# Expert stage with the down projection of one expert inside the gate/up product of the next, and 96-row transposes for the second slot tile

## The chip, the core and the metric

The kernel runs on one core of one Trainium2 chip. The metric is the device time of one execution in microseconds (us), lower is better. TensorE (PE in the profile; PEld is its weight load), VectorE (DVE), ScalarE (ACT), GpSimd (POOL) and the DMA queue of SyncE (SP) each follow a program of their own, and they meet at semaphores.

## What is computed

2048 tokens of width 512 pass a gated cross-attention feed-forward (four experts chosen by token id) and then a mixture of 64 experts with shared weights. The change touches only the 64-expert part. The core of the reference, with T = 2048 tokens, E = 64 experts, capacity C = 192 slots, inner width M = 352, H = 512:

```python
topk_w, topk_i = top_k(masked softmax scores, 6)
slot = flat * C + minimum(pos, C - 1)          # pos: rank of the token within its expert
buf = zeros((E * C, H)).at[slot].set(x[tok]).reshape(E, C, H)
g = einsum('ech,emh->ecm', buf, Wg)
u = einsum('ech,emh->ecm', buf, Wu)
out = einsum('ecm,ehm->ech', silu(g) * u, Wd).reshape(E * C, H)
y = sum(out[slot].reshape(T, K, H) * topk_w[..., None], axis=1)
x = x + tanh(g_ffn) * (y + shared)
```

## The kernel before, in words

Stage A computes the four-expert part. Stage B1 computes the router logits, stage B2 (eight groups of 256 tokens, `stepB`) the shared feed-forward. Stage C (`stepC`, one call per expert, 64 of them) is the expert stage, and it is most of the time. A last stage adds the overflow slot of each expert.

Products are done in float32r with each operand split into a high part (rounded) and a low part (the rest): hi*hi + hi*lo + lo*hi. So each weight chunk, each turned x and each activation passes ACT (a copy, the high part) and DVE (a subtraction, the low part) before PE may read it.

One expert, e, in the kernel before:

- **Loads.** SP loads gate/up weights (1408 KB, `wgu`, line 398) and down weights (512 and 192 KB, `wdA`, `wdB`, lines 401 and 402) into `raw`, which has two halves, one per parity of e. A load waits until DVE has read the half for expert e - 2. SP also stores the last row of each expert (`store_last`, line 432).
- **Rows.** POOL gathers the rows of the 192 slots as a tile of 128 and a tile of 64 into `xg` (`gather_rows`, line 545), and adds the results into `out` by indirect DMA (`add_rows`, line 554); before the adds of an expert it waits until those of the expert before have landed (`s_add`). In its loop it issues the gathers of e + 2 and then the adds of e.
- **Weights.** ACT copies seven chunks (`hi_w`, line 678: four of 128x704, then three of 512 columns), DVE subtracts (`lo_w`, line 1184). One pair of semaphores, `s_whi` and `s_wlo`, counts all seven.
- **PE, in this order** (`stepC`, lines 1521 to 1561): gate and up of expert e for inner tiles m = 0, 1, 2 (128, 128 and 96 wide), each 8 pairs of matmuls, one against the 384 columns of x high and low (line 1533) and one of the low weights against the 192 high columns (line 1535); then the eight transposes of x for e + 1 (`turn_x`, line 1475), alternating 128x128 and 64x64; then down of expert e, five matmuls of 512 columns for each m (lines 1551 and 1554) into banks 4 and 5.
- **Between gate/up and down**, for each m: ACT copies the part of x low (`keep_x_lo`, 700), DVE adds (`gu_sum`, 1214), ACT does silu (706), DVE multiplies (`gated`, 1221), ACT copies the high part (712), DVE subtracts the low part (`lo_act`, 1225 and 1227). PE's down waits for this with `s_alo`, m by m.
- **Out.** ACT scales both parts of the down result (738, 740), DVE adds the second half of the 64-row tile (1248), then POOL adds the rows.
- PSUM: gate/up results alternate between banks 6-7 and 2-3 (`cbank`), so PE may start an m once `gu_sum` of the m two before is done (`s_cg`); turned x is in banks 0 and 1, down in 4 and 5.

The order of the work of ACT and DVE inside an expert is written out by hand in their `stepC`. The loop over experts is unrolled by two, for the parity.

```python
                for k in range(KH):
                    for c, n in enumerate(ROWS):
                        o = (k % 2) * CAP + c * CA
                        last = nc.tensor.transpose(PS[:, k // 2, o:o + n], xg[0:n, par, c, k * P:(k + 1) * P], ident[0:n, 0:n])
```

Of the kernel before, what the change touches and what calls it, by code (L numbers as in the profile page):

```python
# [49 lines left out]
SLOTS = (slice(0, CA), slice(CA, CAP))  # L50
# [26 lines left out]
def build(nc, x, tid, ctxT, g_x, g_f, gateT, wgu, wdA, wdB, sgu, sdA, sdB, out):  # L77
# [6 lines left out]
    with ctx:  # L84
# [51 lines left out]
        def region(start):  # L136
            at = [start]

            def alloc(name, shape, dt):
# [160 lines left out]
        s_whi, s_wlo = sem("w_hi"), sem("w_lo")  # L300
# [17 lines left out]
        W_CHUNKS = [(k * 2 * M, 2 * M, P) for k in range(KH)] + \  # L318
                   [(WGU + i * H, H, MT[i]) for i in range(3)]
# [28 lines left out]
        def _(sp):  # L348
# [44 lines left out]
            def load_w(e, par):  # L393

                first_two = isinstance(e, int) and e < 2
                wait_apart(sp, s_wlo, 0 if first_two else 7 * (e - 2) + KH)
# [3 lines left out]
                wait_apart(sp, s_wlo, 0 if first_two else 7 * (e - 1))  # L400
                sp.dma_start(raw[:, o + WGU:o + WGU + 2 * H], wdA[bass.ds(e, 1)].rearrange("o p n -> (o p) n")).then_inc(s_rawd[par], 16)
                sp.dma_start(raw[0:MT[2], o + WGU + 2 * H:o + WE], wdB[bass.ds(e, 1)].rearrange("o p n -> (o p) n")).then_inc(s_rawd[par], 16)

            for g in range(NGRP - 2):
# [8 lines left out]
                if g in (4, 5):  # L415

                    sp.wait_ge(s_over, 1)
                    load_w(g - 4, g - 4)
# [14 lines left out]
            for e in (2, 3):  # L433
                load_w(e, e % 2)
            store_last(0, 0)
# [17 lines left out]
        def _(pool):  # L453
# [104 lines left out]
            pool.memset(xg[CB:P, :, 1, H:RW], 0.0).then_inc(s_xz, 1)  # L558
# [22 lines left out]
        def _(act):  # L581
# [92 lines left out]
            def hi_w(e, par, k):  # L674
                lo, n, r = W_CHUNKS[k]
                if k == KH:
                    act.wait_ge(s_rawd[par], (e - par) * 16 + 32)
                nc.scalar.activation(w_part(par, 0, lo, n, r), raw[0:r, par * WE + lo:par * WE + lo + n], ACT.Copy).then_inc(s_whi, 1)  # L678

            def wait_w(e, par):  # L680
                act.wait_ge(s_raw[par], (e - par) * 8 + 16)
                if not isinstance(e, int) or e > 1:
                    act.wait_ge(s_cd, 2 * (e - 1))

            def hi_x(e, par, b_):
                act.wait_ge(s_tx, e + 1)
                if not isinstance(e, int) or e > 1:
                    act.wait_ge(s_cgu, 3 * (e - 1))
                nc.scalar.activation(xT[:, par, 2 * b_:2 * b_ + 2, 0, :],
                                     PS[:, b_, 0:2 * CAP].rearrange("p (k n) -> p k n", k=2), ACT.Copy).then_inc(s_xhi, 1)  # L690

            def stepC(e, par, more):
                if more:
                    wait_w(e + 1, 1 - par)
                    hi_w(e + 1, 1 - par, 0)
                def keep_x_lo(m):

                    act.wait_ge(s_cgu, 3 * e + m + 1)
                    at_least(act, s_cg, 3 * e + m - 2 if not isinstance(e, int) or e > 0 else 0)
                    nc.scalar.activation(xlC[0:MT[m], m, :, :], PS[0:MT[m], cbank(par, m), CAP:2 * CAP],  # L700
                                         ACT.Copy).then_inc(s_cxlc, 1)

                def silu(m):
                    act.wait_ge(s_cg, 3 * e + m + 1)
                    at_least(act, s_cac, 3 * e + m - 2 if not isinstance(e, int) or e > 0 else 0)
                    nc.scalar.activation(suC[0:MT[m], m, :], guC[0:MT[m], m, 0, :], ACT.Silu).then_inc(s_csu, 1)  # L706

                def hi_act(m):
                    act.wait_ge(s_cac, 3 * e + m + 1)
                    if not isinstance(e, int) or e > 1:  # L710
                        act.wait_ge(s_cd, 2 * (e - 1))
                    nc.scalar.activation(actC[0:MT[m], par, m, 0:CAP], acC[0:MT[m], m, :], ACT.Copy).then_inc(s_ahi, 1)  # L712
                keep_x_lo(0)
                if more:
                    hi_w(e + 1, 1 - par, 1)
                silu(0)
                hi_act(0)
                keep_x_lo(1)
                if more:
                    hi_w(e + 1, 1 - par, 2)  # L720
                silu(1)
                keep_x_lo(2)
                hi_act(1)
                if more:
                    hi_x(e + 1, 1 - par, 0)
                silu(2)
                if more:
                    hi_x(e + 1, 1 - par, 1)
                hi_act(2)
                if more:  # L730
                    for k in range(3, 7):
                        hi_w(e + 1, 1 - par, k)
                act.wait_ge(s_wc, e + 1)
                if not isinstance(e, int) or e > 1:
# [7 lines left out]

            act.wait_ge(s_gu, 6 * NGRP)
            wait_w(0, 0)
            for k in range(KH):
                hi_w(0, 0, k)
            hi_x(0, 0, 0)
            hi_x(0, 0, 1)
            act.wait_ge(s_dn, NTOK)
            for k in range(KH, len(W_CHUNKS)):  # L750
                hi_w(0, 0, k)
            stepC(0, 0, True)
            stepC(1, 1, True)
            with act.Fori(0, E // 2 - 2) as it:
                stepC(2 * it + 2, 0, True)
                stepC(2 * it + 3, 1, True)
# [871 lines left out]
```

## Time and profile before

| | |
|---|---|
| median of 3 runs | 1238.57 us (1237.19 to 1239.38) |
| the profiled execution: its own time | 1237.37 us |
| its span, first to last instruction | 1235.7 us |
| mean granted TensorE clock | 0.983 |
| PE busy | 1172.9 us, 95% |
| PEld / DVE / ACT / POOL busy | 82% / 74% / 59% / 42% |
| instructions | 24677 |
| mean DMA rate | 194 GB/s |

The span is cut into stages by reading where lines start: the last `stepB` ends and the experts begin near 424 us, the experts end near 1197 us, and the rest is the last stage. A share of busy time is a mean over the whole span, so the stage has to be asked for by its window.

### The profile page before, as it was taken

What the parts mean: (1) busy time and instruction counts of PE and PEld (TensorE: products, weight loads), DVE (VectorE), ACT (ScalarE), POOL (GpSimd) and SP (SyncE); (2) the same over time, 40 slices, a digit from 0 to 9 for tenths busy, and PEclk for the clock granted to TensorE, in tenths of its full rate; (3) what the DMA queues carried; (4) which work ended last, traced back from release to release, by engine and by line L of the source; (5) the groups of instructions that cost most, each with busy time, mean ns of one, the idle gap of its engine ahead of it and who ended that gap; (6) DMA issues with size and microseconds to landing.
All of it is one profiled execution on the core that took longest, in us unless ns stands there. A gap on an engine that the chain in (4) does not pass through costs nothing.

```text
span 1235.7 us, 24677 instructions
## 1 busy us (share of the span) xinstructions
PE 1172.9 (95%) x7030; PEld 1014.6 (82%) x7031; DVE 917.1 (74%) x2066; ACT 734.7 (59%) x1499; POOL 522.8 (42%) x458
## 2 busy tenths in 40 slices
PE   4999989999996999999999999999999999999982
PEld 4788757999996988888888888888888888888871
DVE  7777645762222588888888888888888888888861
ACT  3222243212221487877878787877878787877851
POOL 4444210027776134444443534444443535444433
PEclk8999989999998999999999999999999999999997
DMA  4553250114453378787878878787887878787837
GB/s 168 160 179 121 86 208 1 51 53 136 143 185 74 99 236 263 237 260 236 245 247 238 259 229 261 239 255 246 246 247 238 260 234 262 238 260 242 248 46 136
DMA packets 70451, 240.06 MB, mean 194 GB/s; under 512 B 13263, under 2 KB 15503, under 8 KB 61518
## 3 DMA queue, kind: packets, MB, share of 16 engines
q1 hardware_dynamic: 38382, 169.60, 41.0%
q0 software_dynamic: 32032, 70.01, 22.8%
q8 instruction: 18, 0.29, 0.1%
q14 instruction: 19, 0.16, 0.0%
HBM read 193.25 MB, written 48.46 MB: 196 GB/s over the span
## 4 chain that ended last, share of the span: by engine, by line
PE 82%; POOL 8%; issue 4%; DVE 2%; DMA 2%; ACT 1%; SPq 0%; POOLq 0%; DVEq 0%; ACTq 0%
PE PS L1533 23%; PE PS L1551 12%; PE PS L1535 11%; PE PS L1475 9%; POOL slot_token L535 7%; PE PS L1554 7%; PE PS L1282 5%; PE PS L1284 4%; PE PS L1283 4%; PE PS L1429 2%; PE PS L1388 1%; PE PS L1339 1%; PE PS L1312 1%; DMA rows<-x_rows 1%; PE PS L1380 1%
## 5 line engine op out<-in xcount | busy, mean ns | idle before, releaser
L1533 PE MATMUL PS<-xT,parts 128*128 128x384 f32 (+1 forms) x1536 | 432.1, 352 | 0.0
L1535 PE MATMUL PS<-xT,parts 128*128 128x192 f32 (+1 forms) x1536 | 386.0, 251 | 0.0
L554 POOL DMA_INDIRECT out<-ot,tokc x128 | 201.0, 1571 | 394.0 <-ACT ot L738 346.1
L1184 DVE TENSOR_TENSOR parts<-raw,parts 128x704 fp32r<-128x704 f32 (+2 forms) x448 | 336.2, 796 | 0.3 <-ACT parts L678 0.3
L678 ACT ACTIVATE parts<-raw 128x704 fp32r<-128x704 f32 (+2 forms) x448 | 299.9, 711 | 5.4 <-PE PS L1429 5.4
L1533 PEld LDWEIGHTS PS<-xT,parts 128*128 128x128 f32 (+1 forms) x1536 | 274.7, 179 | 8.8
L1535 PEld LDWEIGHTS PS<-xT,parts 128*128 128x128 f32 (+1 forms) x1536 | 278.6, 181 | 2.8
L1551 PE MATMUL PS<-parts,actC 128*128 128x512 f32 (+1 forms) x576 | 175.1, 412 | 0.3 <-DVE actC L1227 0.3
L545 POOL DMA_INDIRECT xg<-token_rows,gtok x128 | 144.1, 1126 | 68.1 <-issue 38.5
L535 POOL DMA_INDIRECT slot_token<-tok_id,slot_of x96 | 96.6, 1007 | 137.9 <-DVE slot_of L1110 109.0
L1551 PEld LDWEIGHTS PS<-parts,actC 128*128 128x128 f32 (+1 forms) x576 | 98.1, 188 | 33.0 <-DVE actC L1227 14.8
L1554 PE MATMUL PS<-parts,actC 128*128 128x512 f32 (+1 forms) x384 | 119.2, 391 | 0.0
L1475 PE MATMUL PS<-ident,xg 128*128 128x128 f32 (+1 forms) x512 | 118.6, 292 | 0.0
L1221 DVE TENSOR_TENSOR acC<-guC,suC 128x192 f32<-128x192 f32 (+1 forms) x192 | 70.7, 368 | 55.2 <-ACT suC L706 55.1
L1282 PE MATMUL PS<-hTg,parts 128*128 128x256 f32 (+1 forms) x384 | 109.5, 285 | 0.4 <-DVE acB L1158 0.4
L1284 PE MATMUL PS<-hTg,parts 128*128 128x256 f32 (+1 forms) x384 | 108.9, 284 | 0.0
L1283 PE MATMUL PS<-hTg,parts 128*128 128x256 f32 (+1 forms) x384 | 108.9, 283 | 0.0
L1214 DVE TENSOR_TENSOR guC<-PS,xlC 128x384 f32<-128x384 f32 (+1 forms) x192 | 106.3, 554 | 3.0 <-ACT xlC L700 0.8
L1475 PEld LDWEIGHTS PS<-ident,xg 128*128 128x128 f32 (+1 forms) x512 | 69.6, 136 | 46.8 <-issue 0.2
L706 ACT ACTIVATE suC<-guC 128x192 f32<-128x192 f32 (+1 forms) x192 | 69.1, 360 | 55.3 <-DVE guC L1214 52.3
L712 ACT ACTIVATE actC<-acC 128x192 fp32r<-128x192 f32 (+1 forms) x192 | 70.0, 364 | 52.3 <-DVE acC L1221 46.5
L700 ACT ACTIVATE xlC<-PS 128x384 f32<-128x384 f32 (+1 forms) x192 | 91.8, 478 | 15.1 <-PE PS L1535 15.1
(215 smaller groups left out, 1686.3 us busy)
## 6 DMA issues: line engine op xcount, KB each, us to landing
raw<-wgu SPq DMA_DIRECT2D x64, 1408.0 KB, 6.1
raw<-wdA SPq DMA_DIRECT2D x64, 512.0 KB, 6.3
raw<-wdB SPq DMA_DIRECT2D x64, 192.0 KB, 7.9
xrow<-x_rows SPq DMA_DIRECT2D x8, 1024.0 KB, 6.3
token_rows<-rows SPq DMA_DIRECT2D x4, 1152.0 KB, 13.0
raw<-ctxT SPq DMA_DIRECT2D x4, 1024.0 KB, 9.9
out<-xrow SPq DMA_DIRECT2D x8, 512.0 KB, 2.8
out<-fb POOLq DMA_DIRECT2D x8, 512.0 KB, 12.2
```

Source lines behind the costliest of these rows:

```text
L535: pool.indirect_dma_start(slot_token, bass.IndirectOffsetOnAxis(ap=slot_of[:, i, k:k + 1], axis=0), tok_id[:, i:i + 1], None, bounds_check ...
L554: pool.indirect_dma_start(out, bass.IndirectOffsetOnAxis(ap=tokc[0:n, c, e:e + 1], axis=0), ot[0:n, par, c, :], None, bounds_check=T - 1, ...
L678: nc.scalar.activation(w_part(par, 0, lo, n, r), raw[0:r, par * WE + lo:par * WE + lo + n], ACT.Copy).then_inc(s_whi, 1)
L1184: v.tensor_tensor(w_part(par, 1, lo, n, r), raw[0:r, par * WE + lo:par * WE + lo + n], w_part(par, 0, lo, n, r).bitcast(F32), ALU.subtract ...
L1282: mm(dst, ah, bh, start=(n == 0), stop=False)
L1283: mm(dst, ah, bl, start=False, stop=False)
L1284: last = mm(dst, al, bh, start=False, stop=(n == len(terms) - 1))
L1475: last = nc.tensor.transpose(PS[:, k // 2, o:o + n], xg[0:n, par, c, k * P:(k + 1) * P], ident[0:n, 0:n])
L1533: mm(PS[0:r, b0 + u, 0:2 * CAP], w_part(par, 0, lo, r), xT[:, par, k, :, :].rearrange("p t n -> p (t n)"), start=(k == 0), stop=False)
L1535: last = mm(PS[0:r, b0 + u, 0:CAP], w_part(par, 1, lo, r), xT[:, par, k, 0, :], start=False, stop=(k == KH - 1))
L1551: first = mm(PS[:, 4, :], actC[0:r, par, m, pa * 2 * CA:pa * 2 * CA + CA], w[pb], start=(m == 0 and pa == pb), stop=(m == 2 and pa == 1))
L1554: rest = mm(PS[:, 5, :], actC[0:r, par, m, CA:2 * CA], w[pb], start=(m == 0 and pb == 0), stop=(m == 2 and pb == 1))
```

## The change

Cut to its core. Each engine's `stepC` gets the arguments `back` (there is an expert before) and `more` (there is one after).

```diff
-SLOTS = (slice(0, CA), slice(CA, CAP))
+TB = 96
+XW = CA + TB
@@ turn_x
+                    pe.wait_ge(s_xz, 1)
                 for k in range(KH):
-                    for c, n in enumerate(ROWS):
-                        o = (k % 2) * CAP + c * CA
+                    for c, n in enumerate((CA, TB)):
+                        o = (k % 2) * XW + c * CA
                         last = nc.tensor.transpose(PS[:, k // 2, o:o + n], xg[0:n, par, c, k * P:(k + 1) * P], ident[0:n, 0:n])
@@ PE
+            def stepC(e, par, back=True, more=True):
+                expert_gate_up(e, par, 0)
+                if more:
+                    turn_x(e + 1, 1 - par)
+                if back:
+                    expert_down(e - 1, 1 - par)
+                expert_gate_up(e, par, 1)
+                expert_gate_up(e, par, 2)
@@ GpSimd
-            pool.memset(xg[CB:P, :, 1, H:RW], 0.0).then_inc(s_xz, 1)
+            pool.memset(xg[CB:P, :, 1, :], 0.0).then_inc(s_xz, 1)
...
                 if e + 2 < E:
                     gather_rows(e + 2)
-                add_rows(e)
+                if e > 0:
+                    add_rows(e - 1)
+            add_rows(E - 1)
@@ SyncE: the waits of the loads, and their order in the loop
+            def load_gu(e, par):
+                wait_apart(sp, s_wglo, 0 if isinstance(e, int) and e < 2 else KH * (e - 1))
...
+            def load_d(e, par):
+                wait_apart(sp, s_wdlo, 0 if isinstance(e, int) and e < 2 else 3 * (e - 1))
...
                 for p in range(2):
-                    load_w(2 * it + 4 + p, p)
-                    store_last(2 * it + 1 + p, 1 - p)
+                    load_gu(2 * it + 4 + p, p)
+                    store_last(2 * it + p, p)
+                    load_d(2 * it + 3 + p, 1 - p)
@@ ScalarE, q = 1 - par (the waits of back and more left out)
+                keep_x_lo(e - 1, q, 2)
+                hi_act(e - 1, q, 1)
+                hi_gu(e + 1, q, 0)
+                silu(e - 1, 2)
+                hi_gu(e + 1, q, 1)
+                hi_act(e - 1, q, 2)
+                keep_x_lo(e, par, 0)
+                hi_gu(e + 1, q, 2)
+                silu(e, 0)
+                hi_gu(e + 1, q, 3)
+                hi_act(e, par, 0)
+                hi_x(e + 1, q, 0)
+                hi_x(e + 1, q, 1)
+                hi_d(e, par, 0)
+                rows_out(e - 1, q)
+                hi_d(e, par, 1)
+                keep_x_lo(e, par, 1)
+                hi_d(e, par, 2)
+                silu(e, 1)
@@ VectorE, q = 1 - par
+                weights_of(e, par)
+                gu_sum(e - 1, q, 2)
+                lo_act(e - 1, q, 1)
+                lo_gu(e + 1, q, 0)
+                gated(e - 1, 2)
+                lo_gu(e + 1, q, 1)
+                lo_act(e - 1, q, 2)
+                gu_sum(e, par, 0)
+                lo_gu(e + 1, q, 2)
+                gated(e, 0)
+                lo_gu(e + 1, q, 3)
+                lo_act(e, par, 0)
+                lo_x(e + 1, q, 0)
+                lo_x(e + 1, q, 1)
+                lo_d(e, par, 0)
+                rest_out(e - 1, q)
+                lo_d(e, par, 1)
+                gu_sum(e, par, 1)
+                lo_d(e, par, 2)
+                gated(e, 1)
```

The old `hi_w`/`lo_w` over seven chunks become `hi_gu`/`lo_gu` (four chunks, semaphores `s_wghi`, `s_wglo`) and `hi_d`/`lo_d` (three, `s_wdhi`, `s_wdlo`). `expert_down` waits for `s_wdlo`, for the outputs of the expert before to have left banks 4 and 5, and m by m for `s_alo`, as before. `hi_x` and `lo_x` read 192 of each 224 columns. The 32 extra rows that a 96-row transpose reads are cleared once by the wider `memset`; the columns they make in PSUM are not read. The first four experts and the last two stand outside the loops. Everything ahead of stage C and behind it is unchanged.

## Rows read from the trace of the kernel before

**Rows 1.** The page: busy time by engine, and the chain that ended last.

```profile
PE 1172.9 (95%) x7030; PEld 1014.6 (82%) x7031; DVE 917.1 (74%) x2066; ACT 734.7 (59%) x1499; POOL 522.8 (42%) x458
...
PE 82%; POOL 8%; issue 4%; DVE 2%; DMA 2%; ACT 1%; SPq 0%; POOLq 0%; DVEq 0%; ACTq 0%
```

**Rows 2.** Windows, 62 experts: busy us of each engine, clock, DMA share, GB/s.

```profile
431.06:1180.57 749.51, 749.51 (x4405) 645.56 (x4403) 654.15 (x1426) 596.45 (x1240) 332.12 (x247) 1.00 0.80 245
```

**Rows 3.** The transposes of line 1475: durations min/median/max in ns, first and last start.

```profile
L1475 PE MATMUL PS<-ident,xg x512: 270/271/328, 414.3 to 1182.2; 128*128 128x128 f32 x86, 64*128 64x64 f32 x85
```

**Rows 4.** Timeline of PE, one expert: start us, us, instructions merged by line.

```profile
805.81 1.85 PE L1475 MATMUL PS<-ident,xg 128*128 128x128 f32 x8
807.59 0.97 PE L1551 MATMUL PS<-parts,actC 128*128 128x512 f32 x3
808.40 0.62 PE L1554 MATMUL PS<-parts,actC 128*128 128x512 f32 x2
808.86 0.85 PE L1551 MATMUL PS<-parts,actC 128*128 128x512 f32 x3
...
810.00 0.93 PE L1551 MATMUL PS<-parts,actC 96*128 96x512 f32 x3
...
811.22 0.34 PE L1533 MATMUL PS<-xT,parts 128*128 128x384 f32 x1
...
817.90 1.85 PE L1475 MATMUL PS<-ident,xg 128*128 128x128 f32 x8
```

**Rows 5.** Timeline of PE, narrow windows: the transposes from one on, by form.

```profile
818.57 1.19 PE L1475 MATMUL PS<-ident,xg 64*128 64x64 f32 x5
...
818.77 0.99 PE L1475 MATMUL PS<-ident,xg 128*128 128x128 f32 x4
...
819.03 0.73 PE L1475 MATMUL PS<-ident,xg 64*128 64x64 f32 x3
```

**Rows 6.** Timeline of PE, stages B1 and B2: runs of transposes of one form.

```profile
184.96 0.46 PE L1396 MATMUL PS<-ident,lgT 64*128 64x64 f32 x4
...
376.24 1.04 PE L1408 MATMUL PS<-ident,xrow 128*128 128x128 f32 x8
377.03 0.94 PE L1429 MATMUL PS<-parts,actB 128*128 128x512 f32 x3
```

**Rows 7.** Waits in total: us, times, longest.

```profile
DVE acC L1221 <- ACT suC L706: 55.1, 128, 0.4
...
PEld PS L1551 <- DVE actC L1227: 14.8, 65, 0.8
```

**Rows 8.** Timeline of DVE and ACT around the end of a down product.

```profile
811.60 0.67 ACT L738 ACTIVATE ot<-PS,wcol 128x512 f32<-128x512 f32 x1
...
812.16 0.67 ACT L740 ACTIVATE ot<-PS,wcol 64x512 f32<-64x512 f32 x1
...
813.34 0.75 DVE L1248 SCALAR_TENSOR_TENSOR ot<-PS,wcol,ot 64x512 f32<-64x512 f32 x1
...
813.77 0.49 ACT L700 ACTIVATE xlC<-PS 128x384 f32<-128x384 f32 x1 [0.25 <-PE PS L1535]
...
815.06 0.56 DVE L1214 TENSOR_TENSOR guC<-PS,xlC 128x384 f32<-128x384 f32 x1
```

**Rows 9.** DMA, 620 to 1180 us: KB each, median us from issue to landing.

```profile
raw<-wgu SPq DMA_DIRECT2D x45, 1408.0 KB, 6.1
...
out<-ot,tokc POOLq DMA_INDIRECT x94, 8.0
xg<-token_rows,gtok POOLq DMA_INDIRECT x92, 5.8
```

**Rows 10.** Timeline of POOL ahead of the first gather.

```profile
394.88 0.20 POOL L558 MEMSET xg<- 64x128 f32 x1
399.82 1.05 POOL L545 DMA_INDIRECT xg<-token_rows,gtok  x1 [4.74 <-DVE gtok L1130]
```

**Rows 11.** Timeline of PE, last expert.

```profile
1192.65 0.88 PE L1551 MATMUL PS<-parts,actC 128*128 128x512 f32 x3
...
1195.61 0.96 PE L1551 MATMUL PS<-parts,actC 96*128 96x512 f32 x3
...
1196.87 5.08 PE L1291 MATMUL PS<-ident 128*128 128x128 f32 x44
```

More of the change, by code:

```diff
@@ L671, in _, with later @@
             stepB(NGRP - 1, 1, False)
-            def hi_w(e, par, k):
-                lo, n, r = W_CHUNKS[k]
-                if k == KH:
-                    act.wait_ge(s_rawd[par], (e - par) * 16 + 32)
[L678 to L683, printed above, removed]
+            def later(e, n=0):
+                return not isinstance(e, int) or e > n
@@ L685, in hi_x @@
             def hi_x(e, par, b_):
                 act.wait_ge(s_tx, e + 1)
-                if not isinstance(e, int) or e > 1:
+                if later(e, 1):
                     act.wait_ge(s_cgu, 3 * (e - 1))
                 nc.scalar.activation(xT[:, par, 2 * b_:2 * b_ + 2, 0, :],
[L690 to L732, printed above, removed]
@@ new lines, in hi_x, with keep_x_lo @@
+                                     PS[:, b_, 0:2 * XW].rearrange("p (k n) -> p k n", k=2)[:, :, 0:CAP],
+                                     ACT.Copy).then_inc(s_xhi, 1)
+            def keep_x_lo(e, par, m):
+                act.wait_ge(s_cgu, 3 * e + m + 1)
+                if later(e):
+                    act.wait_ge(s_cg, 3 * e + m - 2)
+                nc.scalar.activation(xlC[0:MT[m], m, :, :], PS[0:MT[m], cbank(par, m), CAP:2 * CAP],
+                                     ACT.Copy).then_inc(s_cxlc, 1)
@@ new lines, in silu, with hi_act @@
+            def silu(e, m):
+                act.wait_ge(s_cg, 3 * e + m + 1)
+                if later(e):
+                    act.wait_ge(s_cac, 3 * e + m - 2)
+                nc.scalar.activation(suC[0:MT[m], m, :], guC[0:MT[m], m, 0, :], ACT.Silu).then_inc(s_csu, 1)
+            def hi_act(e, par, m):
+                act.wait_ge(s_cac, 3 * e + m + 1)
+                if later(e, 1):
+                    act.wait_ge(s_cd, 2 * (e - 1))
+                nc.scalar.activation(actC[0:MT[m], par, m, 0:CAP], acC[0:MT[m], m, :], ACT.Copy).then_inc(s_ahi, 1)
@@ L733, in stepC, with rows_out @@
+            def rows_out(e, par):
                 act.wait_ge(s_wc, e + 1)
-                if not isinstance(e, int) or e > 1:
+                if later(e, 1):
                     act.wait_ge(s_add, 32 * (e - 1))
@@ new lines, in lo_act, with rest_out @@
+            def lo_act(e, par, m):
+                dve.wait_ge(s_ahi, 3 * e + m + 1)
+                v.tensor_tensor(actC[0:MT[m], par, m, CAP:CAP + CB], acC[0:MT[m], m, CA:CAP],
+                                actC[0:MT[m], par, m, CA:CAP].bitcast(F32), ALU.subtract)
+                v.tensor_tensor(actC[0:MT[m], par, m, 2 * CA:2 * CAP], acC[0:MT[m], m, 0:CA],
+                                actC[0:MT[m], par, m, 0:CA].bitcast(F32), ALU.subtract).then_inc(s_alo, 1)
+            def rest_out(e, par):
@@ L1254, in _ @@
             residB(NGRP - 1, 1)
-            for k in range(KH, 7):
-                lo_w(0, 0, k)
-            stepC(0, 0, True)
-            stepC(1, 1, True)
-            with dve.Fori(0, E // 2 - 2) as it:
-                stepC(2 * it + 2, 0, True)
-                stepC(2 * it + 3, 1, True)
-            stepC(E - 2, 0, True)
-            stepC(E - 1, 1, False)
+            dve.wait_ge(s_xz, 1)
+            stepC(0, 0, back=False)
+            for e in range(1, 4):
+                stepC(e, e % 2)
+            with dve.Fori(0, E // 2 - 3) as it:
+                stepC(2 * it + 4, 0)
+                stepC(2 * it + 5, 1)
+            stepC(E - 2, 0)
+            stepC(E - 1, 1, more=False)
+            gu_sum(E - 1, 1, 2)
+            lo_act(E - 1, 1, 1)
+            gated(E - 1, 2)
+            lo_act(E - 1, 1, 2)
+            rest_out(E - 1, 1)
             dve.wait_ge(s_ophi, 1)
@@ L1545, in stepC @@
                     pe.wait_ge(s_res, NTOK)
-                def part(m):
+                for m in range(3):
                     r = MT[m]
+                    pe.wait_ge(s_alo, 3 * e + m + 1)
                     w = [w_part(par, pb, WGU + m * H, H, r) for pb in range(2)]
```

228 lines of the change are left out of this document (123 added, 105 removed).

## The prediction

> **What bounds the kernel now.** The page comes first: PE is busy 95% of the span and holds 82% of the chain that ended last [rows 1]. That is a mean over stages, so the window of the expert stage is next: over 62 experts PE is busy for all of 749.51 us, at the full clock of 2.4 GHz (granted 1.00), while DVE has 654.15 and ACT 596.45 [rows 2]. One expert takes 749.51 / 62 = 12.09 us, and the PE timeline gives the same, 817.90 - 805.81 [rows 4]. So only what shortens PE's own list shortens the stage; waits of DVE, ACT or POOL are free as long as PE doesn't feel them. Then PE's list is read piece by piece: gate/up 811.22 to 817.90 is 6.68 us, transposes 805.81 to 807.59 are 1.78, down 807.59 to 811.22 is 3.63 [rows 4]. Busy does not mean useful here: eight transposes of at most 128 columns take 1.78 us, half of what fifteen matmuls of 512 columns take.
>
> **Part 1, 96 rows in place of 64.** The narrow windows show the transposes start 0.20 us (64 rows to 128) and 0.26 us (128 to 64) apart [rows 5]. Runs of one form are much closer: eight of 128x128 reach the next product in 377.03 - 376.24 = 0.79 us, some 0.11 us each with a quick hand-over, and four of 64x64 end 0.46 us after they began, of which the last takes 0.27 [rows 3], so 0.06 us each [rows 6]. Neither size is slow; changing between them is. The first product behind pays too: its three first matmuls take 0.97 behind mixed transposes and 0.94 behind plain ones [rows 4, 6]. From the first transpose on, mixed costs 1.78 + 0.97 = 2.75 us, plain 0.79 + 0.94 = 1.73. Saved: 1.02 us for each of the 64 groups (512 / 8 [rows 3]). Would 96 count with 128? Down answers: its m = 2 matmuls have 96 rows and come straight after 128-row ones, and those three take 0.93, against 0.85 for the m = 1 three [rows 4]; 0.08 in all, where the loader waits for DVE's `lo_act` [rows 7]. Against 0.20 to 0.26 for each change of form, that is no such cost.
>
> The 96-row transpose itself isn't in the trace. It lies between 0.06 and 0.11 us; if time goes with the columns streamed it is halfway, 0.085, and the 1.02 becomes 1.02 + 4 x 0.025 = 1.12. If it costs like a 128-row one, 1.02 stands. No row decides, so I take the middle, 1.07, keeping 1.02 and 1.22 (at 0.06) for the range. 64 x 1.07 = 68.5 us.
>
> The Trainium skill, TensorE: Matmul & The Clock Gate, section LDWEIGHTS, says a weight load takes its columns divided by 1.2, in ns, whatever its rows: 107 for the 128 columns of every transpose here. By that rule the 96-row one costs the full 0.11, and the estimate moves from 68.5 to 65.3. The trace disagrees for 64 rows, which load 128 columns too and follow each other at 0.06 [rows 6].
>
> Its other side: the wider clear of `xg` is nine times the elements of the present 0.20 us one, at most 1.8 us, on POOL, which then idles 4.74 us for the row indices [rows 10]. Zero. `hi_x` and `lo_x` move the same elements. The clear is done by 399.82 [rows 10] and PE asks for it at 414.3 [rows 3]. Zero.
>
> **Part 2, the pipeline on PE.** The same matmuls, so nothing is gained but waits. PE's only regular wait is the one before m = 2 of down: 0.93 - 0.85 = 0.08, and the waits view shows the weight loader waiting there for `lo_act`, 65 times [rows 7]. I take 0.07, 62 x 0.07 = 4.3 us. In the new order down of e - 1 starts 2.30 (gate/up m = 0) + 0.8 us into e, so its last activation, finished on the way, has about 2.3 us more (m = 0 and 1 of down). Nothing is late there next. The period becomes 12.09 - 1.07 - 0.07 = 10.95.
>
> **What must hide inside 10.95.** DVE: 654.15 / 62 = 10.55 us busy, and back-to-back starts are closer than durations, so 10.0 to 10.55. ACT: 9.62. Both fit, DVE barely. The tight loop of the new order runs PE to ACT to DVE to PE: down(e-1) ends, ACT scales twice, DVE does `rest_out`, `lo_d` 1 and `gu_sum(e,1)`, and the next gate/up m = 0 waits for that sum (its banks). Behind the end of a down at 811.22: ACT starts 811.60 and 812.16, ends 812.83; then `rest_out` 0.75, a 512-column subtraction 0.6 (the 704-column one starts 0.8 before its follower), the sum 0.56 [rows 8]: 1.61 + 0.75 + 0.60 + 0.56 = 3.5 us. PE has gate/up m = 1 and 2 meanwhile, 6.68 - 2.30 = 4.4. Slack 0.9. By the other way in, gate/up m = 1 ends, the copy starts 0.25 later and takes 0.49, the sum 0.56: 1.3 us against the 2.1 of m = 2. Slack 0.8. Every other wait of PE is for work half a period old: `lo_gu` and `lo_x` of e + 1 end before `lo_d` begins.
>
> DMA: share 0.80 [rows 2], so 0.80 x 12.09 = 9.7 us of work, 88% of 10.95. On SP's queue the gate/up load of e + 3 is now issued behind the last `lo_gu` of e + 1, in the middle of e, and is wanted two periods less some 4 us later: 18 us for a landing of 6.1 [rows 9]. `store_last` and `load_d` follow in the order in which what they wait for happens, so none holds up another. On POOL the gathers of e + 2 now precede the adds of e - 1. They start at the head of e and are wanted at the transposes of e + 1, over 10 us after the second is issued, against 5.8. The adds wait for the landing of the adds before: first issue, 2.0 us to the second, 8.0 to land [rows 9], so a loop of about 10 us under 10.95. It fits, and an expert's `ot` is wanted only two experts later. POOL's own work, 332.12 / 62 = 5.4 us, fits. All zero.
>
> **Ends.** The tail chain behind the last gate/up (copy, sum, silu, product, copy, subtraction, m = 2 of down) has the same links in the same order; it took 1196.87 - 1192.65 = 4.22 us with its waits and stays [rows 11]. At the head DVE is still busy with stage B's residual, and the first `gu_sum` are further back in its list: 0 to 2 us lost; I take 1.
>
> **Sum.** 68.5 + 4.3 - 1 = 71.8 us off the profiled execution's own 1237.37: 1165.6. The median shown is 1.2 above that execution, so 1167. With the bounds, from 65.3 + 0 - 2 = 63.3 to 78.1 + 4.3 - 0 = 82.4 saved, 1156 to 1175 is this case's own range.
>
> **Rivals.**
> A, DVE becomes the bound. For: 10.55 of 10.95, and its waits for silu today are 55.1 / 128 = 0.43 us each [rows 7]. If two stay, 10.55 + 0.86 = 11.41, 62 x 0.46 = 28.5 us worse: 1195. Against: a weight subtraction now stands in each such gap. 0.15.
> B, the transposes don't get faster: 96 beside 128 pays as 64 does. Then only 4 us is gained: 1234. The Trainium skill, TensorEngine Tiling, lets a contraction of up to 64 run as half an array, for up to twice the speed, which speaks against padding; it also says that changing the tiling mode drains the engine, which fits 0.20 and 0.26. Against: m = 2 of down. 0.06.
> C, slower: DVE's queue blocks PE. Its place is `gu_sum(e,1)`, at the end of a list of twenty, behind `rest_out`, itself behind ACT and the landed adds. Over 1.54 us of waits per expert (12.09 - 10.55), the stage is slower than now. Five hand-offs at 0.43 are 2.15: a period of 12.70, 62 x 0.61 = 38 worse: 1275. Against: the slacks of 0.8 and 0.9 above. 0.06.
>
> **How the numbers follow.** Forecast 0.73, A 0.15, B 0.06, C 0.06. The range goes from the forecast's low end, 1156, up to 1192, over much of A; B and C stay out. A difference of 0.2% (2.5 us) is about what a measurement of this kernel can tell from none. Faster: forecast, A and half of B, 0.91; within: the other half, 0.03; slower: C, 0.06.
>
> **What would show it.** In the new profile: transposes of 128 and 96 rows 0.08 to 0.11 us apart, first transpose to first down matmul under 0.9 us; first transposes of neighbouring experts 10.9 to 11.1 apart; PE without a regular wait; DVE busy over 93% of the stage. Wrong if the period exceeds 11.2: then the wait ahead of gate/up m = 0 or of down names the culprit (`gu_sum`: A or C), and spacings of 0.2 mean B.

## The result: 1172.7 us

| | before | changed |
|---|---|---|
| median of 4 runs each | 1237.94 us (1237.19 to 1239.38) | 1172.70 us (1171.82 to 1178.80) |
| ratio, with its 95% interval | | 0.9482 (0.9449 to 0.9516) |
| the profiled execution: own time / span | 1237.37 / 1235.7 us | 1172.75 / 1170.5 us |
| mean granted clock | 0.983 | 0.977 |

The kernel is 5.2% faster. The prediction was 1167, in a range of 1156 to 1192. Two views give the change in outline: the changed kernel's page (busy time by engine, then the chain that ended last), and the window of 61 experts in steady state, with the columns of [rows 2].

```profile
PE 1105.1 (94%) x7030; PEld 1003.8 (86%) x7031; DVE 907.2 (78%) x2066; ACT 727.6 (62%) x1499; POOL 565.3 (48%) x458
...
PE 79%; POOL 9%; issue 4%; DMA 3%; DVE 2%; ACT 1%; SPq 0%; POOLq 0%; DVEq 0%; ACTq 0%
```

```profile
439.07:1106.85 667.78, 667.78 (x4332) 621.27 (x4332) 630.89 (x1397) 577.31 (x1216) 367.90 (x242) 1.00 0.89 270
```

PE lost 67.8 us of busy time with the same 7030 instructions [rows 1], and it is still busy for every microsecond of the window, at the full clock. The period is 667.78 / 61 = 10.947 us, where 12.09 was [rows 2] and 10.95 was predicted. DVE has 630.89 / 61 = 10.34 of it, ACT 9.46, and the DMA share is 0.89: predicted were 10.0 to 10.55, 9.62 and 88%.

The timeline of PE for one expert answers to [rows 4]; its first transposes now stand ahead of the down product of the expert before. Under it, the view of the transposes' line answers to [rows 3].

```profile
800.34 0.95 PE L1530 MATMUL PS<-ident,xg 128*128 128x128 f32 x8
801.08 0.94 PE L1609 MATMUL PS<-parts,actC 128*128 128x512 f32 x3
...
802.31 0.85 PE L1609 MATMUL PS<-parts,actC 128*128 128x512 f32 x3
...
803.47 0.86 PE L1609 MATMUL PS<-parts,actC 96*128 96x512 f32 x3
...
811.29 0.95 PE L1530 MATMUL PS<-ident,xg 128*128 128x128 f32 x8
```

```profile
L1530 PE MATMUL PS<-ident,xg x512: 246/259/329, 415.8 to 1107.6; 128*128 128x128 f32 x86, 96*128 96x96 f32 x85
```

Eight transposes reach the first down matmul in 801.08 - 800.34 = 0.74 us, where 1.78 was. Each start in turn, the trace has 0.112 us from a 128-row one to the 96-row one behind it, and 0.085 from that to the next 128-row one. The first three matmuls behind them take 0.94, not 0.97, and those of m = 2 now take 0.86, like m = 1's 0.85: the regular wait is gone too. From 1.78 + 0.97 = 2.75 to 0.74 + 0.94 = 1.68 is 1.07 us, the number taken.

**Where 7.2 us are missing.** The sum promised 71.8 us off the profiled execution, and 1237.37 - 1172.75 = 64.6 came. Cut at the same lines in both traces:

| stretch | before to after | promised | found |
|---|---|---|---|
| up to the first gate/up product | 424.39 to 424.87 | -1.1 (one group of transposes) | +0.5 |
| expert stage, to the filler matmuls behind it | 772.48 to 705.04 | -70.7 | -67.4 |
| fillers to the last stage's products | 7.89 to 8.02 | 0 | +0.1 |
| those products to the last instruction | 30.9 to 32.6 | 0 | +1.7 |
| own time beyond the span | 1.67 to 2.25 | 0 | +0.6 |

The largest piece is in the expert stage, and the steady part of it is as predicted. So it must be at an end. The tail chain is not it: the last expert's down runs from 1125.67 to 1129.91, 4.24 us for the 4.22 of [rows 11]. It is at the head: timeline of PE, the last number the idle time and what ended it.

```profile
433.53 0.44 PE L1591 MATMUL PS<-xT,parts 128*128 128x384 f32 x1 [1.04 <-DVE guC L1246]
...
439.07 1.00 PE L1530 MATMUL PS<-ident,xg 128*128 128x128 f32 x8 [3.00 <-DMA xg<-token_rows,gtok]
```

PE waits 1.04 us for a `gu_sum`, and 3.00 us for the gathered rows of the third expert. The prediction had 1 us for the head, and all of it for the `gu_sum`. Why the rows are late is told by two queues, first POOL's, then SP's:

```profile
396.35 1.05 POOL L561 MEMSET xg<- 64x1152 f32 x1
401.27 1.05 POOL L548 DMA_INDIRECT xg<-token_rows,gtok  x1 [3.86 <-DVE gtok L1161]
...
430.08 1.30 POOL L548 DMA_INDIRECT xg<-token_rows,gtok  x1 [23.90 <-DMA out<-xrow]
...
397.99 28.24 SPq L390 DMA_DIRECT2D out<-xrow  x2
426.28 4.59 SPq L397 DMA_DIRECT2D raw<-wgu  x2
```

POOL first has to see the stores of `out` from stage B2 land (the adds write to the same tensor), and that wait stands ahead of its loop, so the gathers of expert 2 are issued at 430.08. They landed at 437.67 and 439.03. In the kernel before they landed at 435.94 and 437.32, but PE wanted them at 443.14. The new order wants them one down product and two gate/up tiles earlier. They also land 1.7 us later than before: they are issued 0.4 to 0.6 us later, and each is 1.2 to 1.4 us longer on its way. SP's order has changed too: its second gate/up load of 1408 KB (the second of the last row, at 430.52) now goes out beside the gathers, where before it stood behind the down weights, at 436.79. That this load makes them slower is an inference here; experiment 3 bears on it.

The last stage's +1.7 goes with the clock. Windows over its 32 products, before and after, the clock in the third column from the right:

```profile
1204.80:1212.50 7.70, 7.66 (x32) 5.86 (x32) 4.84 (x7) 4.66 (x8) 5.25 (x6) 1.00 0.49 69
```

```profile
1137.90:1148.30 10.40, 10.38 (x32) 7.97 (x32) 4.84 (x7) 4.56 (x8) 6.11 (x6) 0.71 0.54 78
```

The same matmuls take 10.4 us instead of 7.7, because for 6.8 us from 1137.1 on the granted level was 1.2 GHz, not 2.4. It fell while PE was idle, waiting 2.94 us for `last_p`. The kernel before has nearly the same wait, 2.82 us, without the fall. Of the 2.7 us that the products take longer, 1.7 come through to the end. All fourteen traces fit this: products of 7.7 us go with 30.7 to 30.9 us from their start to the last instruction, 9.2 us with 31.3 to 31.8, and 10.4 us with 31.7 to 32.5.

### The profile page after: what moved, and what is told of

It is laid out like the page before. It is cut to its first block, busy times and chain, and to the rows that moved or that the text cites. A ratio compares the mean times of both kernels' runs of the same rounds, so it can differ in the third digit from the quotient of the medians.

```text
span 1170.5 us, 24526 instructions
## 1 busy us (share of the span) xinstructions
PE 1105.1 (94%) x7030; PEld 1003.8 (86%) x7031; DVE 907.2 (78%) x2066; ACT 727.6 (62%) x1499; POOL 565.3 (48%) x458
## 4 chain that ended last, share of the span: by engine, by line
PE 79%; POOL 9%; issue 4%; DMA 3%; DVE 2%; ACT 1%; SPq 0%; POOLq 0%; DVEq 0%; ACTq 0%
PE PS L1591 24%; PE PS L1593 11%; PE PS L1609 11%; POOL slot_token L538 8%; PE PS L1612 7%; PE PS L1336 5%; PE PS L1338 5%; PE PS L1337 5%; PE PS L1530 4%; PE PS L1483 2%; PE PS L1442 1%; PE PS L1393 1%; PE PS L1366 1%; DMA rows<-x_rows 1%; PE PS L1434 1%
## 5 line engine op out<-in xcount | busy, mean ns | idle before, releaser
L557 POOL DMA_INDIRECT out<-ot,tokc x128 | 224.0, 1750 | 280.1 <-ACT ot L735 233.3
L1591 PEld LDWEIGHTS PS<-xT,parts 128*128 128x128 f32 (+1 forms) x1536 | 274.7, 179 | 11.2 <-DVE guC L1246 1.3
L1218 DVE TENSOR_TENSOR parts<-raw,parts 128x704 fp32r<-128x704 f32 x256 | 226.5, 886 | 4.8 <-ACT parts L688 0.4
L688 ACT ACTIVATE parts<-raw 128x704 fp32r<-128x704 f32 x256 | 199.0, 779 | 0.0
L548 POOL DMA_INDIRECT xg<-token_rows,gtok x128 | 163.2, 1275 | 70.8 <-issue 40.4
L1609 PE MATMUL PS<-parts,actC 128*128 128x512 f32 (+1 forms) x576 | 169.9, 403 | 0.3 <-DVE actC L1259 0.3
L1224 DVE TENSOR_TENSOR parts<-raw,parts 128x512 fp32r<-128x512 f32 (+1 forms) x192 | 130.2, 678 | 0.1
L1609 PEld LDWEIGHTS PS<-parts,actC 128*128 128x128 f32 (+1 forms) x576 | 103.4, 189 | 20.0 <-DVE actC L1259 1.1
L699 ACT ACTIVATE parts<-raw 128x512 fp32r<-128x512 f32 (+1 forms) x192 | 120.2, 626 | 0.0
L1612 PE MATMUL PS<-parts,actC 128*128 128x512 f32 (+1 forms) x384 | 119.9, 393 | 0.0
L653 ACT ACTIVATE suB<-PS 128x256 f32<-128x256 f32 (+1 forms) x48 | 18.3, 382 | 126.9 <-PE PS L1338 126.9
L1612 PEld LDWEIGHTS PS<-parts,actC 128*128 128x128 f32 (+1 forms) x384 | 72.1, 188 | 17.0
```

Of the source, the lines that this page charges most:

```text
L548: pool.indirect_dma_start(xg[0:n, par, c, :], None, token_rows, bass.IndirectOffsetOnAxis(ap=gtok[0:n, c, e:e + 1], axis=0), bounds_check= ...
L557: pool.indirect_dma_start(out, bass.IndirectOffsetOnAxis(ap=tokc[0:n, c, e:e + 1], axis=0), ot[0:n, par, c, :], None, bounds_check=T - 1, ...
L1218: v.tensor_tensor(w_part(par, 1, lo, n, r), raw[0:r, par * WE + lo:par * WE + lo + n], w_part(par, 0, lo, n, r).bitcast(F32), ALU.subtract ...
L1591: mm(PS[0:r, b0 + u, 0:2 * CAP], w_part(par, 0, lo, r), xT[:, par, k, :, :].rearrange("p t n -> p (t n)"), start=(k == 0), stop=False)
L1609: first = mm(PS[:, 4, :], actC[0:r, par, m, pa * 2 * CA:pa * 2 * CA + CA], w[pb], start=(m == 0 and pa == pb), stop=(m == 2 and pa == 1))
L1612: rest = mm(PS[:, 5, :], actC[0:r, par, m, CA:2 * CA], w[pb], start=(m == 0 and pb == 0), stop=(m == 2 and pb == 1))
```

## The experiments

Each ratio is to the kernel before, measured beside it on the same chip (medians 1239.04 for the first four kernels, 1238.28 for the next four, 1238.95 for the last two; the two kernels of part 2 ran once each, beside 1239.46). The names in brackets are those that the expectations use.

**1. The parts apart, and the size of the second tile.** The kernel before with only the 96-row transposes (`t96_alone`):

```diff
-SLOTS = (slice(0, CA), slice(CA, CAP))
+TB = 96
+XW = CA + TB
@@ turn_x, with hi_x, lo_x and the clear of xg as in the change
-                    for c, n in enumerate(ROWS):
-                        o = (k % 2) * CAP + c * CA
+                    for c, n in enumerate((CA, TB)):
+                        o = (k % 2) * XW + c * CA
```

> The kernel before with the 96-row transposes alone; PE's order stays gate/up, transposes, down of the same expert. Theory S (the two parts add up, as the sum of the prediction has them): transposes save 1.1 us for each of 64 experts, the pipeline only the 0.07 us wait, so this kernel takes 1237 - 68 = about 1169 us, period 11.0 us. Theory I (they need each other): the transposes stood between gate/up m = 2 and the down product that needs its activations, and their 1.8 us hid that chain; with 0.75 us in their place the chain of copy, sum, silu, product, copy, subtraction shows, and DVE, 10.55 busy plus its waits for silu, sets the pace. Then the period is 11.3 to 11.8 us, the time 1190 to 1220, and PE waits for actC (L1227) or for the weights' low parts in every expert.

The changed kernel with tiles of 64 rows, that is, the pipeline alone (`pipe_t64`):

```diff
-TB = 96
+TB = 64
```

> The changed kernel with 64-row transposes again, so the pipeline alone. Theory S: PE's list is as long as before but for the 0.07 us wait, so the period is 10.95 + 1.07 = 12.02 us and the time about 1233 us. Theory I says the same for this one, since the pipeline removes no work from PE. Theory P (the pipeline itself is what gained, the transposes' form did not matter): close to 1173 us. Transposes should stand 0.20 and 0.26 us apart again.

The same, but first the four transposes of 128 rows and then the four of 64, so that the form changes once among the transposes and once behind them:

```diff
+TB = 64
-                for k in range(KH):
-                    for c, n in enumerate((CA, TB)):
+                for c, n in enumerate((CA, TB)):
+                    for k in range(KH):
```

> The changed kernel with 64-row transposes, but the four of 128 rows first and then the four of 64, so the form changes twice per expert instead of eight times. If the change of form is what costs (0.1 us and more each time), this keeps most of the gain: some 4 x 0.11 + 0.26 + 3 x 0.06 + 0.2, 1.0 us instead of 1.8, period about 11.2 us, time 1185 to 1190. If a 64-row transpose is slow in itself beside other work, it is as slow as pipe_t64, about 1233 us.

And with `TB = 128`, so that all eight have one form (`pipe_t128`):

> The changed kernel with 128-row transposes for the second tile too. The new trace has the 96-row ones 0.085 us and the 128-row ones 0.112 us from the next start. If a transpose costs by the columns it streams, this adds 4 x 0.025 = 0.1 us per expert, period 11.05 us, 6 us more, about 1179 us. If the load of its 128 columns of weights sets the pace, nothing changes (1173 us).

Measured:

| kernel | median us | ratio (95%) | period us | expert stage us |
|---|---|---|---|---|
| before | 1239.04 | 1 | 12.09 | 772.5 |
| 96 rows alone | 1194.82 | 0.9647 (0.9630 to 0.9663) | 11.43 | 730.7 |
| pipeline alone, 64 | 1240.91 | 1.0021 (1.0010 to 1.0033) | 12.01 | 772.5 |
| pipeline, 64, grouped | 1188.24 | 0.9596 (0.9580 to 0.9612) | 11.14 | 718.4 |
| pipeline, 128 | 1176.74 | 0.9505 (0.9487 to 0.9524) | 10.98 | 708.7 |
| changed (96) | 1172.70 | 0.9482 (0.9449 to 0.9516) | 10.95 | 705.0 |

The row of the changed kernel is the result's, taken at another time than the four above it. Its executions (1171.8 to 1178.8 us) are clear of all others but those with 128 rows (1175.5 to 1179.9), so the 4.0 us between these two medians are not firm; their periods are.

The pipeline alone takes 0.08 us off the period, 5 us in all, and the head eats it: PE waits 3.2 us for the rows of the third expert there, and soon behind that wait the granted clock is 1.2 GHz for 3.4 us, which makes that one period 1.6 us longer. So the stage is as long as before. The median is 8 us above the 1233 expected; 3 of these lie outside the stage. The 96 rows alone take 0.66 off the period, as theory I had it (11.3 to 11.8). Together they take 1.14, which is 0.40 more than the sum. The waits and the PE timeline of the kernel with 96 rows alone say why.

```profile
DVE acC L1222 <- ACT suC L707: 55.1, 128, 0.4
...
PEld PS L1553 <- DVE actC L1228: 48.7, 117, 0.8
...
PE PS L1553 <- DVE actC L1228: 11.8, 61, 0.3
```

```profile
809.27 0.62 PE L1556 MATMUL PS<-parts,actC 128*128 128x512 f32 x2
810.06 0.96 PE L1553 MATMUL PS<-parts,actC 96*128 96x512 f32 x3 [0.17 <-DVE actC L1228]
```

The wait for `lo_act` ahead of m = 2, 14.8 us in 65 times before [rows 7], is now 48.7 in 117: PE gets to that point about a microsecond sooner, and the activations don't. In the old order the slow transposes were part of the cover of the chain sum, silu, product, copy, subtraction. The pipeline does little for the time of the old PE list; it is what lets the shorter list pay. The prediction costed each part against the list of before and added the costs. The sum came out right since both were made, not since each is worth its price alone.

On the transposes, the groups of the line by form for the kernels with 64 rows, alternating and grouped (busy us, mean ns of one, then idle):

```profile
L1530 PE MATMUL PS<-ident,xg 128*128 128x128 f32 x256 | 80.5, 314 | 3.2 <-DMA xg<-token_rows,gtok 3.2
L1530 PE MATMUL PS<-ident,xg 64*128 64x64 f32 x256 | 69.4, 271 | 0.0
```

```profile
L1530 PE MATMUL PS<-ident,xg 128*128 128x128 f32 x256 | 38.5, 273 | 2.8 <-DMA xg<-token_rows,gtok 2.8
L1530 PE MATMUL PS<-ident,xg 64*128 64x64 f32 x256 | 29.4, 235 | 0.0
```

Alternating, each transpose stands for itself: 256 x 0.314 is the 80.5 us busy. Grouped, they overlap: 256 x 0.273 would be 69.9, and PE is busy for 38.5. What it is worth is in the starts: 12.01 - 11.14 = 0.87 us per expert. In the grouped kernel the starts of one expert are 109, 110, 109, 203, 113, 62, 62 and 152 ns apart. The long steps are the one across the change from 128 rows to 64 (203), the one behind it (113, where the next 64-row ones take 62), and the change to the first down matmul (152, where 96-row transposes take 28). Eight transposes take 0.92 us up to the down product, as the PE timeline below has it, against 1.78 alternating: six changes fewer are 0.86 us, so one change costs about 0.14 us. So it is the change that costs, not the size.

```profile
806.99 0.99 PE L1530 MATMUL PS<-ident,xg 128*128 128x128 f32 x8
807.91 0.97 PE L1609 MATMUL PS<-parts,actC 128*128 128x512 f32 x3
```

At 128 rows each start is 109 ns behind the last, as a price by n has it, n being both the rows and the columns streamed of a transpose. First transpose to first down matmul takes 0.79 us, 0.06 more than at 96, of which 0.033 us reach the period. That lies between the two theories (0.1 and nothing); where the other 0.03 go is open. The grouped kernel came out as expected (11.2 us and 1185 to 1190).

**2. Has DVE room?** The changed kernel with one, or two, more weight subtractions per expert into a tile that nobody reads, beside the ones of the down weights (0.60 us each):

```diff
+        dump = c_("dump", [P, 2, H], F32)
@@ lo_d, i = 0 for the first, 0 and 1 for the second kernel
+                if i < EXTRA:
+                    v.tensor_tensor(dump[0:r, i, :], raw[0:r, par * WE + lo:par * WE + lo + n],
+                                    w_part(par, 0, lo, n, r).bitcast(F32), ALU.subtract)
```

> The changed kernel, with one more subtraction of 128x512 per expert on DVE (0.60 us), into a tile that nobody reads. The new trace has DVE busy 10.34 of 10.95 us per expert, and gu_sum(e,1) ends 0.6 us before PE needs its banks. Theory M (the margin is that 0.6): the period stays at 10.95 or grows by at most 0.1 us, so 1173 to 1179 us. Theory A (DVE is already the bound): the period grows by the whole 0.6, 62 x 0.6 = 37 us more, 1210.

> The same with two more subtractions per expert, 1.2 us. Theory M: DVE then has 10.34 + 1.2 = 11.54 us of work, some 0.6 us beyond the margin, so the period is 11.4 to 11.6, the time 1202 to 1213 us, and PE waits for gu_sum (L1246) at the head of every expert. Theory A: 75 us more, 1248. If the period stays at 10.95, DVE's busy time overstates its work and the margin is over 1.2 us.

They took 1197.87 us and 1233.17 us, one execution each, and the expert stage 731.9 and 766.6 us, which is 27.4 and 62.1 more than the 704.5 of the changed kernel measured again (part 3). Both theories missed both times. Windows over the same 600 us (columns as above), then the wait over the whole execution, first for one extra operation, then for two:

```profile
500.00:1100.00 600.00, 593.30 (x3772) 540.52 (x3771) 579.96 (x1274) 507.81 (x1062) 309.83 (x213) 1.00 0.89 264
...
PE PS L1596 <- DVE guC L1251: 8.5, 30, 1.6
```

```profile
500.00:1100.00 600.00, 563.60 (x3579) 513.37 (x3578) 580.95 (x1262) 482.41 (x1009) 299.60 (x202) 1.00 0.84 251
...
PE PS L1596 <- DVE guC L1251: 46.0, 62, 2.2
```

The stage as a whole overstates it, since the head is worse in both: PE waits there for 5.4 and 4.0 us for the rows (2.4 without the extra work), and the granted clock falls to 1.2 GHz within that wait, for 6.8 and 3.4 us. The steady part is read from the starts of the transposes, here those of the first and the last of 59 periods for each of the two kernels:

```profile
466.42 0.95 PE L1535 MATMUL PS<-ident,xg 128*128 128x128 f32 x8
...
1133.20 0.95 PE L1535 MATMUL PS<-ident,xg 128*128 128x128 f32 x8
```

```profile
465.23 0.95 PE L1535 MATMUL PS<-ident,xg 128*128 128x128 f32 x8
...
1167.49 0.95 PE L1535 MATMUL PS<-ident,xg 128*128 128x128 f32 x8
```

That is (1133.20 - 466.42) / 59 = 11.30 us and, in the same way, 11.90, against 10.95. So of 0.60 us added 0.36 come through to the period, and of 1.20 come 0.96. Either way DVE has 0.24 us of room per expert, where busy time leaves 10.95 - 10.34 = 0.6, and where PE starts on those banks 0.58 us after the sum ends. That is read from the DVE timeline of the changed kernel:

```profile
806.47 0.75 DVE L1264 SCALAR_TENSOR_TENSOR ot<-PS,wcol,ot 64x512 f32<-64x512 f32 x1
...
807.85 0.56 DVE L1246 TENSOR_TENSOR guC<-PS,xlC 128x384 f32<-128x384 f32 x1
...
809.72 0.55 DVE L1246 TENSOR_TENSOR guC<-PS,xlC 96x384 f32<-96x384 f32 x1 [0.31 <-ACT xlC L714]
```

The sum ends at 808.41, and the next gate/up begins at 811.29 - 2.30 = 808.99. DVE is busy for 579.96 of 600 us with one extra operation and for 580.95 with both, 97%, which leaves the same 0.38 us of each expert idle. So it is the bound then, though never full, and 0.6 - 0.38 is nearly the room found. What the 0.38 are made of is open; hand-overs such as the 0.31 us ahead of the sum, for the copy of ACT, are likely. The waits named above are on `gu_sum`, the place that rivals A and C named, and the whole delay stands there: in the mean of 48 experts PE's other starts keep their distance from the first transpose to within 0.02 us, and the gate/up product behind that sum comes 0.35 and 0.96 us later. Neither rival happened, but DVE's part in them was 0.24 us away, not 0.8.

**3. The head.** Once more the changed kernel, unedited (`changed_again`), and then five kernels with an edited head:

> The changed kernel once more, unchanged, on the chip of the three runs that follow. About 1173 us, with the head of the expert stage as in its trace: one wait of some 1.0 us of PE for gu_sum and one of 3.0 us for the gathered rows of the third expert.

The gathers of expert 2 moved ahead of the wait for the stores (`head_gather`):

```diff
+            gather_rows(2)
@@ ahead of the wait for B2's stores; in the loop
-                if e + 2 < E:
+                if 0 < e < E - 2:
```

> The changed kernel, with the gathers for the third expert issued ahead of POOL's wait for the stores of stage B. Theory G (the sum of the prediction was short at the head: the transposes for the third expert now stand ahead of its neighbour's down product and wait for rows that POOL could not fetch before those stores had landed): the gathers start some 4 us sooner, PE's wait of 3.0 us goes, 3 us less than changed_again. Theory D (the landing is set by the DMA queues, full of weights for experts 2 and 3 at that moment): the rows land hardly sooner, under 1 us gained.

That, and two `lo_gu` of expert 1 ahead of DVE's last residual of B2 instead of in the first `stepC` (`head_both`; the guards that leave them out of the first `stepC` are not shown):

```diff
+            lo_gu(1, 1, 0)
+            lo_gu(1, 1, 1)
             residB(NGRP - 1, 1)
```

> head_gather, and DVE subtracts the first two gate/up chunks of the second expert ahead of the last residual of stage B, where it now idles 2.2 us. If DVE's late start is what makes the first gu_sum late, PE's 1.0 us wait goes too: 1 us less than head_gather. If not, the same time.

The same, with 33 filler products in place of 22 between the expert stage and the last one; the trace has 66 matmuls for them in place of 44 (`head_both_warm`):

```diff
-            keep_warm(7, 22)
+            keep_warm(7, 33)
```

> head_both, with 33 instead of 22 filler products before the last stage, so that TensorE has no gap of 2.9 us ahead of it. In the trace of the changed kernel the granted clock fell to 1.2 GHz just there, in the one of before it did not, and the last stage took 1.7 us longer. If that is what differs: up to 1.7 us less than head_both. If the last stage is set by POOL's stores: no change.

The gathers, and SP's load of the gate/up weights of expert 2 ahead of its last store instead of behind it (`head_loads`):

```diff
+            load_gu(2, 0)
             b2_store(NGRP - 1, 1)
-            load_gu(2, 0)
```

> head_gather, and SP issues the gate/up load of the third expert ahead of its last store of stage B instead of behind it. In the traces so far the raw half is free from 421 us on, but SP waits until 425 for the residual that it is to store, the DMA engines move nothing meanwhile, and then two loads of 1408 KB, a store and the gathers all want them at once; the gathers land 7 to 9 us after they were issued. Theory Q (the rows of the third expert are late because the queues are full, and the queues are full because that load stands behind a store): the wait of 2.3 us of PE for the rows goes, the stage from its first product to the fillers takes 702.0 us instead of 704.3. If the landing stays late all the same, 704.3.

And that with the second copy and sum of the first expert ahead of its down weights, on ACT and DVE (`head_all`):

```diff
+                if not back:
+                    keep_x_lo(e, par, 1)
@@ ahead of hi_d(e, par, 0), left out where it stood; and on DVE
+                if not back:
+                    gu_sum(e, par, 1)
```

> head_loads, and for the first expert alone, which has no down product beside it, keep_x_lo and gu_sum of m = 1 stand ahead of the work on its down weights in the lists of ACT and DVE. Theory L (PE's 1.0 us wait for gu_sum at the head is a matter of the place in those lists, since the lists are laid out for a step in which PE has a down product of 3.5 us to do; that DVE started late was refuted by head_both): that wait goes too, the stage takes 701.0 us, the kernel some 1169. If it stays, 702.

| kernel | median of 5, us | ratio (95%) | PE's head waits: sum, rows | expert stage us |
|---|---|---|---|---|
| changed, again | 1172.27 | 0.9472 (0.9453 to 0.9490) | 1.0, 2.4 | 704.5 |
| gathers early | 1168.67 | 0.9432 (0.9407 to 0.9456) | 1.0, 2.3 | 704.3 |
| and two `lo_gu` early | 1171.03 | 0.9448 (0.9426 to 0.9469) | 1.0, 2.0 | 705.6 |
| and more fillers | 1170.20 | 0.9451 (0.9430 to 0.9472) | 1.0, 2.2 | 704.2 |
| gathers and load early | 1168.08 | 0.9427 (0.9415 to 0.9440) | 1.0, none | 701.8 |
| and the first sum early | 1168.25 | 0.9425 (0.9411 to 0.9438) | 0.5 (a later sum), none | 701.5 |

The early gathers alone do not do what theory G said. They are issued at 425.49, 4.6 us sooner, and yet land at 432.99 and 437.0, the second 9.5 us after its issue; PE's wait is 2.3 us, where it was 2.4, and the stage is 0.2 us shorter. The median is 3.6 us lower all the same, about what theory G promised, but the two intervals of the ratio overlap, the five executions spread over 8.2 us, and the profiled one doesn't have those 3.6 us at this wait, so they are not put down to it.

```profile
425.49 1.71 POOL L548 DMA_INDIRECT xg<-token_rows,gtok  x1 [20.65 <-DVE wcol L1240]
427.50 1.51 POOL L548 DMA_INDIRECT xg<-token_rows,gtok  x1 [0.30 <-issue]
```

SP issues the 1408 KB of expert 2's weights at 425.05, right behind its last store and in the same microsecond as the first gather. With this load ahead of that store (420.40 in the rows below, SP's queue), gathers issued at 425.77 and 427.78 land at 430.11 and 431.67, 4.3 and 3.9 us after their issue. The wait for rows is gone, and the stage is 2.7 us shorter than that of the unedited kernel: theory Q, which gave 702.0. The second block is the one wait of PE at the head that is left.

```profile
397.23 0.59 SPq L390 DMA_DIRECT2D out<-xrow  x1
420.40 0.34 SPq L397 DMA_DIRECT2D raw<-wgu  x1
424.89 0.40 SPq L390 DMA_DIRECT2D out<-xrow  x1
429.57 0.33 SPq L397 DMA_DIRECT2D raw<-wgu  x1
```

```profile
PE PS L1592 <- DVE guC L1247: 1.0, 1, 1.0
```

So the weights' bytes beside the gathers were enough to keep the rows late, even with the gathers issued early, and both moves together end the wait. Whether the early load would do it without the early gathers was not run and stays open. The 1.0 us for the sum isn't DVE's late start: work taken off DVE there left it at 1.0. Moving the copy and the sum themselves takes it away, but the next sum is then 0.54 us late at 444.1, and the time is the same: of theory L's 1.0 us the stage has 0.3. Of these, the version with gathers and load early is the one to keep: 1168.08 us (1166.64 to 1168.83), where the unedited kernel had 1172.27 (1170.75 to 1175.26).

The 705.6 us of the kernel with two `lo_gu` early hold a stretch of 3.4 us at 1.2 GHz, from 439.65 on, behind the wait for the rows; the 704.2 with more fillers, the same program up to there, hold none.

The fillers' run has its last products at the full level (7.71 us; 9.23 without them). The 22 more matmuls take 2.5 us, but they take them out of PE's wait for `last_p`, which falls from 2.8 to 0.4 us, so the products start no later. From their start to the last instruction it is 30.9 us instead of 31.7, and the medians differ by the same 0.8, which is less than executions of one kernel spread. But the gathers-and-load kernel, with the old number of fillers and the same wait, has them at the full level too, behind a wait of 2.84 us:

```profile
1133.60:1141.30 7.70, 7.69 (x32) 5.90 (x32) 4.84 (x7) 4.61 (x8) 5.20 (x6) 1.00 0.47 67
```

What decides this level is open.

## Why the prediction was right, and where it wasn't

- **96-row transposes: right, in size and in reason.** 1.07 us was taken and 1.07 found (2.75 to 1.68 at the transposes and the first product). The middle choice for the 96-row transpose, 0.085, is what the trace has. The Trainium skill, TensorE: Matmul & The Clock Gate, section LDWEIGHTS, has a load of 128 columns take 107 ns whatever its rows, and so 65.3 for the 68.5 us. The spacings of 0.062, 0.085 and 0.109 to 0.112 us for 64, 96 and 128 rows, all with 128 columns loaded, go against it as the pace of a run of transposes. They follow n, which is both the rows and the columns streamed; no run tells these two apart.
- **Form changes as the cause: right.** Rival B fell. A change costs about 0.14 us. Grouping the 64-row transposes, with their size left as it was, brings back 0.87 of the 12.01 - 10.95 = 1.06 us between alternating 64 and 96 rows.
- **The pipeline at 4.3 us: right as measured by itself, wrong as an account.** The period fell by 0.08 alone (0.07 predicted). But "nothing is gained but waits" looked at the waits of before. Without it, the 96 rows bring 0.66, not 1.07 per expert. The step should have asked of each part alone what is late next; for the transposes that was `lo_act`, about 0.5 us late. That the sum fits although its parts do not is in part luck: it held since both parts were made.
- **DVE "fits, barely": right.** The slacks of 0.9 and 0.8, though, were worked out for one hand-over with everything ahead of it on time. At that place the changed kernel's trace has 0.58 us, and the room when DVE's whole list grows is 0.24.
- **The DMA and queue terms in steady state: right at zero.** Share 0.89 (88% promised), no wait of PE for rows or weights there. The clear of `xg` took 1.05 us (bound 1.8) and POOL still idled 3.86 behind it.
- **The head: this step failed.** "At the head ... 0 to 2 us lost; I take 1" counted DVE alone. The `gu_sum` part was right in size, 1.04, and half so in reason: DVE's late start isn't it (`head_both` left it at 1.0), its place in the lists is (`head_all`). The gathers were costed at zero by "over 10 us after the second is issued", which holds for the loop and not for expert 2, whose gathers stand behind a wait of 23.9 us. They cost 3.0. Nor did the sum ask what goes out beside them: SP's second gate/up load stands there in the new order. The kernel with gathers and load early showed it: its stage is 701.8, 70.7 less than before's, the predicted size.
- **The rest, 4.2 us:** the stages ahead (1.6), the last stage with its clock (1.7), the fillers (0.1) and what lies around the span (0.6) were taken as unchanged, and 0.3 of the stage is spread over it. Executions of other kernels with the same code there give 30.7 to 32.3 us for the last stage, so this is a spread that one profiled execution can't show. Why the earlier stages differed was not settled.

## What to carry to other kernels

Keep the row counts of neighbouring transposes in one form: padding 64 rows to 96 or even to 128 costs less than a change of form, and grouping is the second best. Before adding up the parts of a change, ask of each one alone which wait it uncovers; two parts may be worth more than their sum, as a pipeline here is worth 0.08 us alone and 0.48 with the faster list under it. And cost a software pipeline's first rounds apart from its steady state: what has a whole period to land in the loop may stand behind a wait of the stage before.

## What was not expected of the hardware

- Two transposes of 96 rows and of 128 rows in alternation run as one form would; no other size between 64 and 128 was tried. A change between 64 and 128 rows costs about 0.14 us on top of the transposes' own time (eight transposes with eight changes take 1.78 us, with two changes 0.92).
- DVE at 97% busy was as full as it got: with 0.6 and with 1.2 us more work for each expert the same 0.38 us stayed idle. The idle time of the changed kernel, 0.6 us, overstated its room of 0.24 by a factor of 2.5.
- Two gathers issued within 2.5 us of a load of 1408 KB took 7.5 and 9.5 us to land, and 4.3 and 3.9 us with that load issued 4.6 us sooner.
- The same 32 matmuls behind a PE wait of 2.7 to 3.1 us ran at 2.4 GHz throughout in the kernel before and in the last but one of the head's kernels (7.70 us), and partly at 1.2 GHz in the eleven others (9.2 to 10.5).
